# A graph network of four layers on eight cores: the order of calls on four engines, written anew

## The chip, the cores and the metric

The kernel runs on all 8 cores of one Trainium2 chip (cores 0 to 3 are one die, 4 to 7 the other). Each core works on its own sixteen of the 128 graphs and no core waits for another. The metric is the time on the device of the slowest core, in microseconds (us); the times below are medians of runs. Engines: TensorE (PE, its weight load PEld), ScalarE (ACT), VectorE (DVE), GpSimd (POOL) and SyncE (SP), which here only issues transfers.

## What is computed

128 graphs of 128 nodes with 256 features each (float32) go through four layers. Each layer is `x = x + layer(relu(layernorm(x)))`, and all use one adjacency matrix `adj`. Cut to what matters:

```
# layer 0: MLP, dense attention, MLP, masked attention
o = relu(h @ mlp1 + b1);  o = elu(gat(o, None, W_fc, a_fc)) + o
o = relu(o @ mlp2 + b2);  o = elu(gat(o, adj, W_hand, a_hand)) + o;  x += relu(o)
# gat(v): g = v @ W;  e = leaky_relu(g @ a[:F] + (g @ a[F:]).T);  masked where adj == 0
#         elu(softmax(e) @ g)
# layer 1: four heads of such an attention, elu;          x += heads
# layer 2: four heads, q k^T / 8 masked by adj, softmax, times v, then @ wo.T + bo
# layer 3: e = leaky_relu((h @ W1) @ (h @ W2).T), masked; x += relu(softmax(e) @ (h @ W3))
```

## The kernel before

A core's sixteen graphs are eight units u = 0 to 7 of two graphs. Every tile of a unit is 128 partitions by 512 or 256 numbers. A float32 product is made as three products of split operands (a high part and the small rest: hi·hi, hi·lo, lo·hi; lines L407, L408, L409), so most values pass through a pair of calls `..._hi` on ScalarE and `..._lo` on VectorE before TensorE can use them. Transposes on TensorE are L418.

The work of one unit is a chain of short functions, each on one engine and each written as a call `name(u, ...)`. In layer 0: `a_stats` (DVE), `a_rstd` (POOL), `a_normalise` (DVE), `xt` (PE), `xt_hi` (ACT), `xt_lo` (DVE), `m1(u, j)` (PE, then ACT), `m1_hi`, `m1_lo`, `h1(u, g)` (PE, then ACT), `dots`, `diag` (DVE), `s1` (PE), `lrelu` (ACT), `less_max` (DVE), `exp` (ACT), `inverse` (DVE), `norm` (POOL), `p` (PE, the transpose of the softmax), `pt` (ACT), `v1` (PE), `e1`, `elu_u`, `e2`, `elu_f` (the elu, ACT and DVE in turn), `out1_hi`, `out1_lo`, `m2` (PE, then ACT), `m2_hi`, `m2_lo`, `h2`, and so on through the second attention to `y0`, which adds to x. Layers 1 and 2 go alike with names that begin with `b_` (`b_stats`, `b_rstd`, `b_normalise`, `bx`, `bx_hi`, `bx_lo`, `f_l1`, `nodes`, `qk`, `s_l1`, `s_l2`, `b_exp`, `b_inverse`, `b_norm`, `bp`, `b_pt`, `v_l1`, `v_l2`, `y_l2`), layer 3 with names that end in `_c`. `weight_hi(0, i)` (ACT, L719) and `weight_lo(0, i)` (DVE, L960) split the weights, i = 6 and 7 the second MLP weight, 8 the hand weight; the transfers of these three end in one semaphore. Beside these chains GpSimd has three functions on whole 128x512 tiles that are wanted only much later: `x1_less_1` (L1321), `out_bias` (L1329), `c_whole` (L1341). `warm` is a block of products without use at the start.

What sets the order is one list of calls per engine, written out by hand and run once from top to bottom: 316 calls on TensorE (from L687), 407 on ScalarE (from L906), 436 on VectorE (from L1224), 112 on GpSimd (from L1348). Work of several units is interleaved in each. Between engines there are only semaphores: a call waits for its inputs, for the previous user of its PSUM bank (`claim`, by the table `BANK_JOBS`, eight banks) and for the last reader of its SBUF page (`room`, by `PAGE_TILES`, 53 pages). Within an engine a call that waits holds up every later one. SyncE issues all loads in a fixed order at the start (x of unit 0, first MLP weight, x1, W_fc, x2, second MLP weight, adj, hand weight, x3, the rest) and stores `out[u]` as each unit ends.

The lists have for instance, on TensorE and on ScalarE:

```
warm(0, 0); xt(0); warm(0, 1); m1(0, 0); m1(0, 1); xt(1); m1(1, 0); m1(1, 1); h1(0, 0); ...
weight_hi(0, 0); weight_hi(0, 1); xt_hi(0); m1(0, 0); m1_hi(0, 0); weight_hi(0, 2); xt_hi(1); ...
```

Of the kernel before, what the change touches and what calls it, by code (L numbers as in the profile page):

```python
# [104 lines left out]
def gnn_stack_kernel(nc, ins, out):  # L105
# [17 lines left out]
    with ctx:  # L123
# [220 lines left out]
        with nc.Block() as block:  # L344
# [44 lines left out]
            def _(pe):  # L389
# [312 lines left out]
                v_l1(4); qk(3, "2k"); nodes(3, 2); s_l2(3); m2(6, 0); p(7, 0); y0(5); m2(6, 1); v1(7, 0); h_c(1); bx(4, 2); v1(7, 1)
                bx(5, 1); bp(3, 2, 0); h2(6); bp(3, 2, 1); f_l1(5); qk(4, "2k"); v_l2(3); m2(7, 0); s_l1(5, 0); s_l1(5, 1); s2(6); y_l2(3)
                nodes(5, 1); qk(4, "2q"); m2(7, 1); p(6, 1); bp(5, 1, 0); x_c(2); bp(5, 1, 1); v2(6); v_l1(5); x_c(3); h_c(2); y0(6)
                s_l2(4); g_c(1); h2(7); g_c(2); bx(6, 1); s_c(0); nodes(4, 2); f_l1(6); s2(7); nodes(6, 1); bp(4, 2, 0); bp(4, 2, 1)
                bx(5, 2); s_l1(6, 0); s_l1(6, 1); v_l2(4); s_c(1); g_c(3); p(7, 1); s_c(2); v2(7); bp(6, 1, 0); y_l2(4); bp(6, 1, 1)
                nodes(5, 2); v_l1(6); qk(5, "2q"); y0(7); qk(5, "2k"); p_c(0); x_c(4); p_c(1); p_c(2); s_l2(5); bx(6, 2); g_c(4); bx(7, 1)
                qk(6, "2k"); qk(6, "2q"); bp(5, 2, 0); f_l1(7); bp(5, 2, 1); s_l2(6); v_l2(5); y_c(0); s_l1(7, 0); s_l1(7, 1); y_c(1)
                nodes(7, 1); y_c(2); bp(6, 2, 0); y_l2(5); nodes(6, 2); bp(6, 2, 1); bp(7, 1, 0); s_c(3); bp(7, 1, 1); v_l2(6); v_l1(7)
# [697 lines left out]
```

## Time and profile before

| what | value |
|---|---|
| median of 3 runs | 350.01 us (349.89 to 350.13) |
| profiled execution, its own time | 350.37 us |
| its span on the slowest core (core 6) | 348.6 us |
| spans of the eight cores | 346.7 to 348.6 us |
| granted TensorE clock, mean of each core | 0.996 to 1.000 |
| PE / PEld / DVE / ACT / POOL busy | 94% / 85% / 82% / 75% / 33% |
| instructions PE / DVE / ACT / POOL | 2520 / 779 / 776 / 154 |

The profiled execution took 1.8 us more than the span of its slowest core; that is what lies before the first and behind the last instruction. The profiled run is 0.36 us above the median. In the views, a line number is that of the kernel, "out<-in" names the written and read tiles without their numbers, and a number in square brackets is the time that the engine sat idle before the row, with the instruction that ended it.

### The profile page before, as it was taken

The page shows a single profiled execution, that of the slowest core. Times are in us where ns is not written, and L with a number is a line of the kernel's source. Part 1 is how long each engine was busy: PE and PEld are TensorE (multiplying, and loading weights), DVE is VectorE, ACT ScalarE, POOL GpSimd, SP SyncE. Part 2 cuts the span into 40 slices and gives each one's busy share as a digit, 9 for nine tenths or more (in the row PEclk, how much of TensorE's full clock was granted, in tenths as well). Part 3 has the DMA queues.
Part 4 walks back from the last instruction along what each step waited for, and adds up shares of the span by engine and source line. Part 5 has one row for each costly group of instructions (what it writes and reads, how often), then busy time and mean ns, then how long its engine had stood idle before and what let it go on. Part 6 is the DMA issues. An engine that isn't in the chain of part 4 may idle for free. (4 is left out here: it accounts for less than half of the span.)

```text
span 348.6 us, 7616 instructions; the slowest of 8 cores (346.7 to 348.6 us)
## 1 busy us (share of the span) xinstructions
PE 326.5 (94%) x2520; PEld 296.1 (85%) x2520; DVE 286.4 (82%) x779; ACT 262.5 (75%) x776; POOL 115.7 (33%) x154
## 2 busy tenths in 40 slices
PE   6799989999899999999999999989999999998995
PEld 5787978999699898898898799979988998987874
DVE  5788989999998889997998979997995885774342
ACT  3757966889857999889956898679579979835633
POOL 2131030212404153622514324533355432831530
PEclk9999999999999999999999999999999999999999
DMA  7997000000000000000000000000000000200002
GB/s 166 274 230 244 3 0 3 0 2 1 2 1 2 0 4 0 3 2 1 2 1 2 1 2 0 3 1 2 2 0 4 0 2 2 91 2 33 0 30 92
DMA packets 5510, 10.53 MB, mean 30 GB/s; under 512 B 736, under 2 KB 864, under 8 KB 5472
## 3 DMA queue, kind: packets, MB, share of 16 engines
q1 hardware_dynamic: 5472, 10.04, 10.2%
q8 instruction: 21, 0.34, 0.5%
q14 instruction: 17, 0.14, 0.1%
HBM read 7.94 MB, written 2.10 MB: 29 GB/s over the span
## 5 line engine op out<-in xcount | busy, mean ns | idle before, releaser
L1316 POOL TENSOR_TENSOR page<-page,stat 128x512 f32<-128x512 f32 x32 | 35.3, 1106 | 66.6 <-DVE stat L1161 36.7
L418 PE MATMUL bank<-ident,page 128*128 128x128 f32 x336 | 49.7, 276 | 6.8 <-DVE page L1024 3.0
L418 PEld LDWEIGHTS bank<-ident,page 128*128 128x128 f32 x336 | 38.2, 141 | 13.1 <-DVE page L1024 4.6
L407 PE MATMUL bank<-page_f32r,mlp_w_hi 128*128 128x256 f32 x128 | 38.0, 297 | 2.8 <-DVE page_f32r L1040 2.8
L1291 POOL TENSOR_TENSOR stat<-stat,eps_t 128x2 f32<-128x2 f32 x32 | 9.4, 293 | 85.1 <-DVE stat L1019 85.1
L408 PE MATMUL bank<-page_f32r,mlp_w_hi 128*128 128x256 f32 x128 | 36.1, 282 | 0.0
L409 PE MATMUL bank<-page_f32r,mlp_w_lo 128*128 128x256 f32 x128 | 36.1, 282 | 0.0
L1024 DVE TENSOR_SCALAR page<-x,stat 128x256 f32<-128x256 f32 x64 | 28.5, 489 | 6.0 <-POOL stat L1293 5.9
L1306 POOL TENSOR_TENSOR page<-page,stat 128x256 f32<-128x256 f32 x16 | 10.7, 671 | 57.5 <-DVE stat L1081 57.5
L407 PEld LDWEIGHTS bank<-page_f32r,mlp_w_hi 128*128 128x128 f32 x128 | 24.4, 191 | 3.6 <-DVE page_f32r L1040 3.2
L407 PE MATMUL bank<-fc_w_hi,page_f32r 128*128 128x512 f32 x64 | 26.1, 409 | 0.0
L1293 POOL TENSOR_TENSOR stat<-stat,pow_t 128x2 f32<-128x2 f32 x32 | 25.2, 789 | 2.5
L839 ACT ACTIVATE page<-bank,stat 128x128 f32<-128x128 f32 x64 | 22.7, 381 | 4.5 <-DVE stat L1156 4.4
L409 PE MATMUL bank<-fc_w_hi,page_f32r 128*128 128x512 f32 x64 | 25.0, 391 | 0.0
L408 PE MATMUL bank<-fc_w_lo,page_f32r 128*128 128x512 f32 x64 | 25.0, 391 | 0.0
L839 ACT ACTIVATE page<-page,stat 128x128 f32<-128x128 f32 x64 | 24.9, 409 | 0.0
L408 PEld LDWEIGHTS bank<-page_f32r,mlp_w_hi 128*128 128x128 f32 x128 | 24.4, 191 | 0.1
L409 PEld LDWEIGHTS bank<-page_f32r,mlp_w_lo 128*128 128x128 f32 x128 | 24.4, 191 | 0.0
L1015 DVE BATCH_NORM_STATS2 stat<-x 128x6 f32<-128x256 f32 x64 | 23.7, 412 | 0.8 <-DMA x<-in_x 0.5
L1065 DVE SCALAR_TENSOR_TENSOR page<-page,fc_a 128x512 f32<-128x512 f32 x32 | 22.4, 737 | 0.9 <-ACT page L744 0.9
L847 ACT ACTIVATE page<-bank 128x512 f32<-128x512 f32 x32 | 18.9, 605 | 3.2 <-PE bank L418 3.2
L1099 DVE SCALAR_TENSOR_TENSOR page<-page 128x512 f32<-128x512 f32 x24 | 18.8, 789 | 0.1
(210 smaller groups left out, 1144.4 us busy)
## 6 DMA issues: line engine op xcount, KB each, us to landing
x<-in_x SPq DMA_DIRECT2D x8, 256.0 KB, 11.0
out<-x SPq DMA_DIRECT2D x8, 256.0 KB, 2.0
page<-in_w_mlp SPq DMA_DIRECT2D x4, 256.0 KB, 6.9
page<-in_w_fc SPq DMA_DIRECT2D x4, 256.0 KB, 7.4
fc_a<-in_a_fc SPq DMA_DIRECT2D x1, 512.0 KB, 10.7
rows<-in_rows SPq DMA_DIRECT2D x1, 512.0 KB, 13.1
page<-in_w_hand SPq DMA_DIRECT2D x1, 256.0 KB, 10.2
page<-in_w_l1T SPq DMA_DIRECT2D x1, 256.0 KB, 13.5
```

What stands on the lines that cost most here:

```text
L407: nc.tensor.matmul(psum, lhs[0], rhs[0], start=start, stop=False)
L408: nc.tensor.matmul(psum, lhs[0], rhs[1], start=False, stop=False)
L409: return nc.tensor.matmul(psum, lhs[1], rhs[0], start=False, stop=stop)
L418: last = nc.tensor.transpose(psum[:, i * P:(i + 1) * P], s, ident[:, :])
L839: last = nc.scalar.activation(z[:, h * N:(h + 1) * N], src[:, h * N:(h + 1) * N], ACT.Exp, bias=row_max(u)[:, g * HEADS + h:g * HEADS + h ...
L847: nc.scalar.activation(tile(f"bpt{l}", u, g), bank(f"{l}p", u, g)[:, :], ACT.Copy).then_inc(J[f"{l}p"].taken, 1)
L1015: last = nc.vector.bn_stats(st[:, g, :], src[:, g, :])
L1024: last = nc.vector.tensor_scalar(xn[:, g, :], src[:, g, :], mv[:, g, 0:1], rs[:, g:g + 1], ALU.subtract, ALU.mult)
L1065: last = nc.vector.scalar_tensor_tensor(out=unused[:, 0:a.shape[2]], in0=h, scalar=1.0, in1=a[:, k, :], op0=ALU.mult, op1=ALU.mult, accum_ ...
L1099: nc.vector.scalar_tensor_tensor(out=dst, in0=tile("e", u, k), scalar=-1.0, in1=rest, op0=ALU.add, op1=ALU.add).then_inc(elu_step("f", u, ...
L1293: return nc.gpsimd.tensor_tensor(rs, ve, pow_t[:, :], ALU.pow)
L1316: nc.gpsimd.tensor_tensor(z, z, spread(row_inv(u)[:, g * HEADS:(g + 1) * HEADS]), ALU.mult).then_inc(S[f"b{l}_norm"], 1)
```

## The change

The four lists are written in another order: 156 of the 316 places of TensorE's list hold another call, 282 of 407 on ScalarE, 292 of 436 on VectorE, 71 of 112 on GpSimd. Each list holds the same calls as before. The tables of banks and pages, the functions, their waits and the list of SyncE are untouched. Most calls move by one to five places within the same stretch of work. Two lines of each of three lists (VectorE's list is one line longer where it stands in the file, since TensorE's and ScalarE's break in other places: line numbers of VectorE and GpSimd functions are one higher in the new file):

```
-                warm(0, 0); xt(0); warm(0, 1); m1(0, 0); m1(0, 1); xt(1); m1(1, 0); m1(1, 1); h1(0, 0); h1(0, 1); xt(2); h1(1, 0); xt(3)
+                warm(0, 0); warm(0, 1); xt(0); m1(0, 0); m1(0, 1); xt(1); m1(1, 0); m1(1, 1); h1(0, 0); h1(0, 1); xt(2); h1(1, 0); xt(3)
...
-                h1(2, 0); p(1, 0); xt(4); h2(0); v1(1, 0); v1(1, 1); xt(5); h1(2, 1); h1(3, 0); s2(0); h1(3, 1); m2(1, 0); s1(2); p(0, 1)
+                p(1, 0); xt(4); h1(2, 0); v1(1, 0); v1(1, 1); h2(0); h1(2, 1); xt(5); h1(3, 0); s2(0); h1(3, 1); m2(1, 0); s1(2); p(0, 1)
...
-                m1_hi(0, 1); weight_hi(0, 4); weight_hi(0, 5); m1(1, 0); m1_hi(1, 0); m1(1, 1); m1_hi(1, 1); h1(0, 0); weight_hi(0, 6)
+                m1_hi(0, 1); weight_hi(0, 4); weight_hi(0, 5); m1(1, 0); m1_hi(1, 0); m1(1, 1); weight_hi(0, 6); m1_hi(1, 1)
+                weight_hi(0, 7); h1(0, 0); weight_hi(0, 8); h1(0, 1); h1(1, 0); lrelu(0, 0); xt_hi(2); exp(0, 0); weight_hi(0, 9); xt_hi(3)
...
-                a_rstd(0); a_rstd(1); a_rstd(2); a_rstd(3); norm(0, 0); a_rstd(4); a_rstd(5); norm(1, 0); norm(0, 1); a_rstd(6); norm(2, 0)
+                a_rstd(0); a_rstd(1); a_rstd(2); a_rstd(3); a_rstd(4); norm(0, 0); norm(1, 0); a_rstd(5); a_rstd(6); norm(0, 1); norm(2, 0)
```

What stands on the engines at three places. First ScalarE at the start of the kernel, between the relu of m1(1,1) (L733, page33) and the copies of h1(0,0) and h1(0,1) (L744, pages 37 and 40); L719 splits the second MLP weight (pages 7 and 8) and the hand weight (page 9), L739 is m1_hi(1,1):

```order
 L733 ACTIVATE page33<-bank5,vectors 128x256 x2
+L719 ACTIVATE mlp2_w_hi<-page7 128x512
 L739 ACTIVATE page35_f32r_84<-page33 128x512
+L719 ACTIVATE mlp2_w_hi<-page8 128x512
 L744 ACTIVATE page37<-bank6 128x512
-L719 ACTIVATE mlp2_w_hi<-page7 128x512
+L719 ACTIVATE hand_w_hi<-page9 128x512
 L744 ACTIVATE page40<-bank7 128x512
```

The three splits that followed the first copy of h1 now stand among and ahead of m1_hi(1,1) and the copies.

Second, GpSimd and TensorE where the softmax of unit 1 is normalised and transposed (28 to 61 us). GpSimd before: norm(0,0) is page38, norm(1,0) page49, norm(0,1) page35, and each pair L1291, L1293 is one a_rstd.

```order
L1306 TENSOR_TENSOR page38<-page38,stat0 128x256
L1291 TENSOR_TENSOR stat4<-stat4,eps_t 128x2
L1293 TENSOR_TENSOR stat4<-stat4,pow_t 128x2
L1291 TENSOR_TENSOR stat5<-stat5,eps_t 128x2
L1293 TENSOR_TENSOR stat5<-stat5,pow_t 128x2
L1306 TENSOR_TENSOR page49<-page49,stat1 128x256
L1306 TENSOR_TENSOR page35<-page35,stat0 128x256
```

The same calls on GpSimd now (its line numbers are one higher), with a_rstd(6) between:

```order
L1292 TENSOR_TENSOR stat4<-stat4,eps_t 128x2
L1294 TENSOR_TENSOR stat4<-stat4,pow_t 128x2
L1307 TENSOR_TENSOR page38<-page38,stat0 128x256
L1307 TENSOR_TENSOR page49<-page49,stat1 128x256
L1292 TENSOR_TENSOR stat5<-stat5,eps_t 128x2
L1294 TENSOR_TENSOR stat5<-stat5,pow_t 128x2
L1292 TENSOR_TENSOR stat6<-stat6,eps_t 128x2
L1294 TENSOR_TENSOR stat6<-stat6,pow_t 128x2
L1307 TENSOR_TENSOR page35<-page35,stat0 128x256
```

norm(1,0) moved ahead of a_rstd(5). TensorE at that place, behind the last product of m2(0,1) (bank5) and ahead of h1(2,0) (bank7):

```order
 L409 MATMUL bank5<-page5_f32r_54,mlp2_w_lo 128x256
+L418 MATMUL bank3<-ident,page49 128x128 x2
+L418 MATMUL bank2<-ident,page43 128x128 x4
 L407 MATMUL bank7<-fc_w_hi,page2_f32r_51 128x512
 L408 MATMUL bank7<-fc_w_lo,page2_f32r_51 128x512
```

p(1,0) (bank3) and xt(4) (bank2) moved ahead of h1(2,0).

Third, VectorE between y0(5) (x5<-bank1,x5) and b_normalise(5,1) (page40), near 225 us. Before: b_normalise(4,2) is page48, L1161 and L1165 are b_inverse(3,2,0), L1087 and L1089 are elu_u(7,0).

```order
L1114 SCALAR_TENSOR_TENSOR x5<-bank1,x5 128x512
L1015 BN_STATS stat5<-x5 128x6 x2
L1017 MEMSET carrier 128x1
L1019 BN_AGGR stat5<-stat5 128x2 x2
L1024 TENSOR_SCALAR page48<-x4,stat4 128x256 x2
L1161 RECIPROCAL stat3<-stat3 128x4
L1165 TENSOR_SCALAR stat3<-stat3,has_edge 128x4
L1087 TENSOR_SCALAR page15<-page15 128x512
L1089 SCALAR_TENSOR_TENSOR page13<-bank4,page13 128x512
L1024 TENSOR_SCALAR page40<-x5,stat5 128x256 x2
```

The same place on VectorE now:

```order
L1115 SCALAR_TENSOR_TENSOR x5<-bank1,x5 128x512
L1157 TENSOR_REDUCE stat3<-bank0 128x4
L1016 BN_STATS stat5<-x5 128x6 x2
L1018 MEMSET carrier 128x1
L1020 BN_AGGR stat5<-stat5 128x2 x2
L1157 TENSOR_REDUCE stat3<-bank6 128x4
L1181 TENSOR_TENSOR page36<-bank2,rows 128x512
L1162 RECIPROCAL stat3<-stat3 128x4
L1166 TENSOR_SCALAR stat3<-stat3,has_edge 128x4
L1025 TENSOR_SCALAR page40<-x5,stat5 128x256 x2
L1025 TENSOR_SCALAR page48<-x4,stat4 128x256 x2
```

b_normalise(5,1) moved ahead of b_normalise(4,2) and elu_u(7,0); b_max2 (L1157) and v_bias (L1181) of unit 3, which stood ahead of y0(5), now stand behind it.

Some further moves that the next part names: on VectorE m2_lo(2) stands ahead of dots(4,0,0) and elu_f(1,2) in place of behind them, on TensorE v1(2,1) and s2(1) stand between p(3,0) and v1(3,0), and p(7,0) stands ahead of nodes(3,2), s_l2(3) and m2(6,0) in place of behind them, with exp(7,0), inverse(7,0) and norm(7,0) earlier on their engines. From v_l1(7) on, unit 7's calls stand in the old order on every engine.

## Rows read from the trace of the kernel before

**Rows 1.** The page: engine, busy us, share of the span, instructions.

```profile
PE 326.5 (94%) x2520; PEld 296.1 (85%) x2520; DVE 286.4 (82%) x779; ACT 262.5 (75%) x776; POOL 115.7 (33%) x154
```

**Rows 2.** Busy us (and instructions) by stage; then PEclk, DMA share, GB/s.

```profile
0.00:40.00 40.00, 33.49 (x212) 30.03 (x213) 31.53 (x106) 25.26 (x53) 7.10 (x21) 1.00 0.76 200
40.00:100.00 60.00, 56.32 (x400) 51.46 (x398) 57.22 (x153) 47.69 (x125) 13.42 (x16) 1.00 0.01 1
100.00:303.00 203.00, 197.99 (x1609) 180.62 (x1609) 175.94 (x463) 168.54 (x533) 81.18 (x98) 1.00 0.02 5
303.00:348.60 45.60, 38.65 (x310) 33.96 (x304) 21.72 (x60) 21.00 (x67) 13.96 (x20) 0.98 0.09 32
```

**Rows 3.** Waits of TensorE, 0 to 40 us: us in total, times, longest.

```profile
PE bank L407 <- DVE page_f32r L1040: 2.8, 2, 1.7
PE bank L481 <- POOL pow_t L1285: 1.9, 1, 1.9
PE bank L418 <- DVE page L1024: 1.7, 2, 1.0
```

**Rows 4.** Waits of TensorE, 40 to 100 us.

```profile
PE bank L407 <- DVE page_f32r L1110: 1.7, 1, 1.7
PE bank L418 <- POOL page L1306: 1.4, 1, 1.4
PE bank L519 <- ACT page L765: 0.5, 1, 0.5
```

**Rows 5.** Waits of VectorE, 40 to 100 us.

```profile
DVE page L1065 <- ACT page L800: 1.3, 1, 1.3
DVE page_f32r L1130 <- ACT page_f32r L806: 0.8, 1, 0.8
```

**Rows 6.** Waits of TensorE, 100 to 303 us.

```profile
PE bank L545 <- DVE page L1072: 1.6, 3, 0.8
PE bank L418 <- DVE page L1024: 1.2, 2, 0.8
PE bank L445 <- DVE page_f32r L1130: 0.5, 1, 0.5
PE bank L418 <- POOL page L1316: 0.5, 1, 0.5
PE bank L418 <- POOL page L1306: 0.4, 1, 0.4
PE bank L584 <- DVE row_pair L1148: 0.3, 1, 0.3
PE bank L599 <- ACT page L847: 0.2, 1, 0.2
```

**Rows 7.** Timeline of SyncE: start us, us, engine, line, operation.

```profile
10.01 0.45 SPq L354 DMA_DIRECT2D page<-in_w_hand  x1
```

**Rows 8.** The page's DMA issues: KB each, us from issue to landing.

```profile
page<-in_w_hand SPq DMA_DIRECT2D x1, 256.0 KB, 10.2
```

**Rows 9.** Timeline of ScalarE, 18 to 22 us.

```profile
18.59 0.63 ACT L739 ACTIVATE page_f32r<-page 128x512 fp32r<-128x512 f32 x1
20.46 0.60 ACT L744 ACTIVATE page<-bank 128x512 f32<-128x512 f32 x1 [1.24 <-PE bank L409]
20.96 0.62 ACT L719 ACTIVATE mlp_w_hi<-page 128x512 fp32r<-128x512 f32 x1
```

**Rows 10.** Timeline of GpSimd, 44 to 48 us.

```profile
44.36 0.33 POOL L1291 TENSOR_TENSOR stat<-stat,eps_t 128x2 f32<-128x2 f32 x1 [12.20 <-DVE stat L1019]
44.77 1.94 POOL L1293 TENSOR_TENSOR stat<-stat,pow_t 128x2 f32<-128x2 f32 x1
46.68 0.61 POOL L1306 TENSOR_TENSOR page<-page,stat 128x256 f32<-128x256 f32 x1
```

**Rows 11.** The line of the dots: duration ns least/median/most, starts.

```profile
L1065 DVE SCALAR_TENSOR_TENSOR page<-page,fc_a x32: 658/685/1522, 22.2 to 204.7; 128x512 f32<-128x512 f32 x32
```

**Rows 12.** Timeline of GpSimd, 90 to 96 us.

```profile
90.22 2.49 POOL L1316 TENSOR_TENSOR page<-page,stat 128x512 f32<-128x512 f32 x2 [4.60 <-DVE stat L1161]
92.67 1.48 POOL L1321 TENSOR_TENSOR x<-x,minus 128x512 f32<-128x512 f32 x1
```

More of the change, by code:

```diff
@@ L702, in _ @@
[L702 to L709, printed above, removed]
@@ L714, in _ @@
+                nodes(7, 2); g_c(6); bp(7, 2, 0); bp(7, 2, 1); y_c(4); v_l2(7); s_c(5); y_l2(7); s_c(6); p_c(5); h_c(5); h_c(6); x_c(7)
+                y_c(5); p_c(6); g_c(7); s_c(7); h_c(7); y_c(6); p_c(7); y_c(7)
             @block.scalar
@@ L1231, in _ @@
-                dots(2, 0, 1); elu_f(1, 1); out1_lo(1, 0); less_max(0, 1); weight_lo(0, 13); xt_lo(4); inverse(0, 1); diag(2, 0)
-                out1_lo(1, 1); dots(3, 0, 0); a_normalise(6); dots(3, 0, 1); less_max(2, 0); diag(3, 0); m2_lo(1); weight_lo(0, 14)
-                inverse(2, 0); elu_u(0, 2); xt_lo(5); elu_f(0, 2); xt_lo(6); less_max(3, 0); dots(1, 1, 0); y0(0); inverse(3, 0)
-                b_stats(0, 1); elu_u(2, 0); dots(1, 1, 1); b_normalise(0, 1); diag(1, 1); elu_u(2, 1); bx_lo(0, 1); elu_f(2, 0)
@@ new lines, in _ @@
+                b_inverse(0, 1, 0); a_normalise(7); m2_lo(2); elu_f(3, 1); m1_lo(5, 0); b_inverse(0, 1, 1); dots(4, 0, 0); out1_lo(3, 1)
+                dots(4, 0, 1); dots(2, 1, 0); diag(4, 0); dots(2, 1, 1); elu_f(1, 2); m1_lo(5, 1); diag(2, 1); elu(0); y0(1); b_stats(0, 2)
+                b_stats(1, 1); less_max(2, 1); less_max(4, 0); b_normalise(0, 2); b_normalise(1, 1); m2_lo(3); inverse(2, 1); inverse(4, 0)
+                xt_lo(7); bx_lo(1, 1); bx_lo(0, 2); dots(3, 1, 0); f_split(1); dots(3, 1, 1); rows_2(1); diag(3, 1); rows_3(1)
@@ new lines, in _ @@
+                less_max(4, 1); b_less_max(3, 0); inverse(4, 1); b_less_max(3, 1); elu(2); b_stats(2, 2); dots(6, 0, 0); b_inverse(3, 1, 0)
+                b_normalise(2, 2); elu_u(5, 0); b_inverse(3, 1, 1); elu_u(4, 2); heads_lo(1); elu_f(5, 0); elu_f(4, 2); elu_u(5, 1)
+                bx_lo(2, 2); elu_f(5, 1); y_l2(1); y0(4); x_c_lo(0); out1_lo(5, 0); dots(6, 0, 1); out1_lo(5, 1); elu(3); c_stats(1)
+                b_stats(3, 2); b_stats(4, 1); b_max2(2, 0); diag(6, 0); b_max2(2, 1); b_normalise(4, 1); m2_lo(5); b_inverse(2, 2, 0)
@@ new lines, in _ @@
+                out1_lo(6, 0); inverse(7, 0); elu_f(5, 2); elu(4); elu_f(6, 1); b_stats(4, 2); out1_lo(6, 1); y0(5); b_max2(3, 0)
+                b_stats(5, 1); b_max2(3, 1); v_bias(3); b_inverse(3, 2, 0); b_normalise(5, 1); b_normalise(4, 2); elu_u(7, 0)
+                b_inverse(3, 2, 1); bx_lo(5, 1); m2_lo(6); elu_f(7, 0); bx_lo(4, 2); f_split(5); elu_u(7, 1); out1_lo(7, 0); dots(6, 1, 0)
+                rows_2(5); dots(6, 1, 1); rows_3(5); elu_f(7, 1); diag(6, 1); heads_lo(3); b_less_max(5, 0); b_less_max(5, 1)
@@ new lines, in _ @@
+                less_max(6, 1); c_normalise(2); out1_lo(7, 1); b_inverse(5, 1, 0); y_l2(3); inverse(6, 1); b_inverse(5, 1, 1); c_stats(3)
+                m2_lo(7); c_normalise(3); x_c_lo(2); elu_u(6, 2); elu(5); elu_f(6, 2); b_stats(5, 2); y0(6); x_c_lo(3); b_stats(6, 1)
+                b_max2(4, 0); b_max2(4, 1); b_normalise(6, 1); dots(7, 1, 0); b_inverse(4, 2, 0); dots(7, 1, 1); bx_lo(6, 1); diag(7, 1)
+                b_normalise(5, 2); b_inverse(4, 2, 1); f_split(6); v_bias(4); rows_2(6); less_max(7, 1); rows_3(6); inverse(7, 1)
```

218 lines of the change are left out of this document (106 added, 112 removed).

## The prediction

> **What bounds the kernel now.** Read the busy shares first: TensorE is busy for 94% of the span [rows 1], so the whole kernel has 22 us of TensorE idle time to give. The table by stages says where it lies and who is the second in each stage [rows 2]. From 0 to 40 us TensorE is idle for 6.5 us while weights arrive. From 40 to 100 us it is idle for 3.7 us, and VectorE is nearly as full (57.2 of 60.0, idle 2.8). From 100 to 303 us it is idle for 5.0 us, and VectorE has 27 us of slack. After 303 us only unit 7 is left to start its last two layers, and its chain (last product of layer 1, elu, normalisation, queries, scores, softmax, and layer 3 in the same way) takes 45.6 us with 7.0 us of TensorE idle; the work of the other units fills the gaps of that chain. The clock is granted at 1.00 in the first three stages and at 0.98 in the last.
>
> Then read what TensorE waits for in each stage. Ahead of 40 us [rows 3] the waits are for split inputs and normalised inputs. From 40 to 100 us there are three [rows 4]: p(1,0) for its softmax from GpSimd, 1.4; h2(2) for m2_lo(2), 1.7; v1(3,0) for pt(3,0), 0.5. What VectorE itself waits for in that stage is in [rows 5]. From 100 to 303 us ten single waits make 4.7 us, a mean of 0.47 [rows 6]. A new order can win these few microseconds and no more.
>
> **The change part by part.** Each engine keeps the same calls, with the same tiles and the same waits; the busy times stay (TensorE 326.5 [rows 1]). Only idle time can move. I sum stage by stage against the profiled execution, 350.37, which is 0.36 above the median 350.01.
>
> Start, 0 to 40 us. ScalarE's split of the second MLP weight now stands ahead of m1_hi(1,1) and of h1(0,0), and that of the hand weight ahead of h1(0,1). These splits wait for one transfer group, whose last part is issued at 10.01 us [rows 7] and lands 10.2 us later [rows 8], so at 20.2. Before, m1_hi(1,1) ran at 18.59 and h1(0,0), the first of its kind, at 20.46 [rows 9]. Now they come after 20.2 and after one and two splits of 0.62 [rows 9]: m1_hi(1,1) near 20.8, so 2.2 late, and h1(0,0) 1.5 late. Of that, TensorE feels only what its own queue doesn't cover: h1(0,0), h1(0,1) and xt(2) stand between and take 6 us, and their results are wanted again when VectorE forms the dots. xt(3) and s1(0) come about 0.5 later. The second warm-up block ahead of xt(0) costs nothing, since xt_hi(0) waits for the weight splits in front of it; one more split ahead of xt_hi(1) lengthens the 1.7 that m1(1,0) waits for xt_lo(1) (L1040) [rows 3] by 0.3. Against these 0.8 stand the statistics of unit 3, now called earlier, which take about 0.2 from the 0.7 that xt(3) waits (the smaller part of the 1.7 for L1024 in [rows 3]). Ends: nothing (all covered, the waits of [rows 3] stay as they are) and +2.2 (nothing covered). I take **+0.6**, nearer the covered end, as VectorE was idle 8.5 us in this stage [rows 2].
>
> 40 to 100 us. On GpSimd norm(1,0) moves ahead of a_rstd(5). Before, it started at 46.68, behind 0.33 and 1.94 of a_rstd(5) that began at 44.36 [rows 10], and p(1,0) waited 1.4 for it. In the new order norm(1,0) starts when inverse(1,0) is there, over 2 us earlier, while TensorE's p(1,0) moves ahead of h1(2,0) (three microseconds of products that then cover pt(1,0)). That wait goes. m2_lo(2) moves forward on VectorE past four and a half microseconds of other work, h2(2) moves 1.2 forward, and its 1.7 goes. Between pt(3,0) and v1(3,0) now stand v1(2,1) and s2(1), about 1.7 us of products: the 0.5 goes. Together 3.6 of waits. But in this stage TensorE can't gain more than VectorE does, because both carry the same chain from dots to out1_lo, and VectorE has only 2.8 of idle [rows 2]. Of this the 1.3 ahead of dots(0,1,0) [rows 5], which waits for the page that h2(0) fills, goes with the earlier p(1,0) and with elu_u(1,0) and elu_f(1,0) called ahead of the dots. The 0.8 of bx_lo(0,1) for bx_hi(0,1) [rows 5] I keep, since on ScalarE lrelu(1,1) and exp(1,1) now stand ahead of bx_hi(0,1); of the rest of the 2.8, 0.7, I count 0.5. So the stage gives **-1.8**; its ends are 0 (every wait comes back at the next VectorE call) and -2.8 (VectorE never idle).
>
> 100 to 303 us. Here VectorE has slack, and an earlier producer helps. bx(5,1) waits for b_normalise(5,1), which now stands ahead of b_normalise(4,2) and elu_u(7,0). bp(0,2,1) and bx(3,1) get the same treatment (b_norm and b_rstd earlier); s_l1(4,0) and s2(5) get one small product ahead; p(7,0) moves four microseconds of TensorE work forward with norm(7,0), inverse(7,0) and exp(7,0) ahead of it; f_l1(5) waits for bx_lo(5,1), which moves 2.9 forward while f_l1(5) moves 2.0. From [rows 6] these seven are: L545 0.4 of the 1.6, L418 behind L1024 1.2, L445 0.5, L418 behind L1316 0.5, L418 behind L1306 0.4, L584 0.3, so 3.3. The other 1.2 of L545 (s2(4), s2(7)) and L599's 0.2 keep their surroundings and stay. What comes back: with every call nearer to its producer, nine calls lose most of their margin (y0(1), y0(2), p(3,1), p(5,1), bp(4,1,1), x_c(2), m2(7,1), v_l1(5), bp(6,2,0)). Which of them turn into waits the rows don't show. I count a third of them at the mean wait of this stage: 3 x 0.47 = +1.4 [rows 6]. The stage gives -3.3 + 1.4, about **-2.0** with the unrounded waits (3.36 and 1.4); ends 0 and -3.4.
>
> 303 us to the end: from v_l1(7) on, the calls of unit 7 keep their order on all four engines, and what is moved among units 4, 5 and 6 (s_c, y_c, h_c) lies in the gaps. **0**; the cover of these moved calls is TensorE's idle time of 7.0 in the stage [rows 2]; if one of them stood in front of a late call of unit 7, it would cost its own products, less than a mean wait of 0.5.
>
> Sum: +0.6 -1.8 -2.0 + 0 = -3.2. Profiled 350.37 - 3.2 = 347.2; less 0.36, **346.8**.
>
> **The rivals.** *R1, nothing comes back.* The new order leaves every producer in time: start +0.3, middle -2.8, late -3.4, so -5.9 and 344.1. For it speaks that the seven late waits are single and short; against it that nine margins shrink at the same time.
>
> *R2, the chain of unit 7 decides.* From h2(7) at about 253 us on, the order on TensorE is nearly the old one, and in 252 us of earlier work a gain only helps if unit 7 and the units before it all come forward together. If the new small waits equal the old ones, the time stays: -0.3, 349.7. For it: nine margins shrink for seven waits that go. Against it: TensorE is 97 to 98% busy up to 303 us [rows 2], so idle removed in front does reach unit 7.
>
> *R3, VectorE and GpSimd block each other, and the new places do it more often: slower.* The dots of 128x512 take 685 ns in the median and 1522 at most [rows 11]. The long ones in the trace lie where GpSimd works on 128x512 tiles: 2.49 us from 90.22 and 1.48 from 92.67 [rows 12]. The change moves some twenty GpSimd calls on whole 128x512 tiles (x1_less_1, out_bias, c_whole) by 2 to 10 us, and their new neighbours can't be known from durations, as a mean duration holds the blocking of the old places. One blocked VectorE operation costs 1522 - 685 = 0.84. Ahead of a product that is already without margin, each such hit is a TensorE wait. The time passes the old one from the fourth hit on (3.2 / 0.84 = 3.8); with five it is 5 x 0.84 - 3.2 = +1.0, 351.0. From 40 to 100 us, where VectorE is full, every hit counts. Against it: hits that exist now go away as well, and from 100 us on VectorE has 27 us of slack.
>
> The Trainium skill ("SBUF — State Buffer", Who interferes with whom) says that VectorE with two inputs in SBUF and GpSimd reading SBUF share one port pair under an exclusive lock: whoever starts first holds it for the whole instruction and the other fully blocks. The trace agrees with the direction (685 against 1522 ns).
>
> That the change doesn't do what it says is excluded: the lists hold the same calls as before, only in other places.
>
> **How the numbers follow.** The forecast, with its own range of 345.0 to 349.0, gets 0.57; R1 0.12; R2 0.15; R3 0.16. Range: 344.3 (half of R1 in it) to 350.6 (all of R2, the foot of R3), which leaves out about 0.06 and 0.14. 0.2% is 0.7 us, about what a measurement of this kernel can tell from no change. Faster by more: 0.57 + 0.12 + 0.03 of R2 = 0.72. Within it: 0.11 of R2. Slower: 0.16 + 0.01 = 0.17.
>
> **What the profile of the changed kernel would show.** Start: m1_hi(1,1) after 20.2 us, xt(3) half a microsecond later. Middle: no wait of p(1,0) on GpSimd's softmax, none of h2(2) on m2_lo(2), TensorE idle of 40 to 100 us near 1.9 and VectorE's near 1.0. Late: TensorE idle of the stage to v_l1(7) near 3.0 in place of 5.0, with new single waits under 0.6 at some of the nine calls. End: v_l1(7) near 300.4 and about 45 us from there to the end. R1 would show v_l1(7) near 297.7; R3 more VectorE operations over 1.2 us and a larger VectorE sum than 286.4. The prediction is wrong if the start alone costs over 2 us, if new waits over 1 us stand on TensorE after 100 us, or if the last 45 us change.

## The result and the profile after

| | median, us | to the kernel before, runs of the same chips | profiled execution | its slowest span |
|---|---|---|---|---|
| before | 350.01, later 350.4 to 351.4 | | 350.37 | 348.6 |
| changed | 348.73 (348.44 to 349.26, 7 runs) | 0.9936 (0.9914 to 0.9958) | 348.94 | 346.3 |

The changed kernel is 0.64% faster, about 2.2 us by the ratio (0.0064 x 350.4; its interval is 1.5 to 3.0 us), where 3.2 us were forecast. Against 350.01, the median from which the forecast counted, the difference is only 1.3 us. The profiled span fell by 2.3 us. A few executions of the kernel before, not of the others, took 374 to 385 us, with a granted clock of 0.82 to 0.94 on one die; the ratios leave them out.

The busy shares and the stages after, to be laid beside [rows 1] and [rows 2] (columns as there; the last stage is cut at the shorter span, and the slowest core is now core 2):

```profile
PE 326.7 (94%) x2520; PEld 297.3 (86%) x2520; DVE 288.8 (83%) x779; ACT 262.5 (76%) x776; POOL 115.7 (33%) x154
```

```profile
0.00:40.00 40.00, 34.04 (x212) 30.55 (x213) 32.30 (x107) 25.05 (x54) 8.46 (x21) 1.00 0.73 200
40.00:100.00 60.00, 58.08 (x409) 52.82 (x407) 58.52 (x157) 48.78 (x128) 12.17 (x16) 1.00 0.01 1
100.00:303.00 203.00, 198.57 (x1623) 182.00 (x1622) 178.29 (x465) 168.06 (x531) 82.16 (x100) 1.00 0.02 5
303.00:346.30 43.30, 36.04 (x284) 31.88 (x282) 19.72 (x53) 20.64 (x65) 12.92 (x17) 0.98 0.08 31
```

TensorE, ScalarE and GpSimd work as long as before. VectorE works 2.4 us longer (288.8 for 286.4), with the same 779 instructions: some of them last longer. There are not more of the very long ones: 10 VectorE operations took over 1.2 us, where 11 did before. TensorE's idle time from 40 to 100 us fell from 3.7 to 1.9 us, from 100 to 303 us from 5.0 to 4.4 us.

Windows of a fixed length hold other calls in each kernel. A cleaner measure is the distance between the starts of the same calls of TensorE, chosen so that the same set of calls lies between them in both orders. The three starts, from TensorE's timeline of the changed kernel (m2(0,0), h1(5,0), v_l1(7)):

```profile
40.35 0.34 PE L407 MATMUL bank<-page_f32r,mlp_w_hi 128*128 128x256 f32 x1
...
100.64 0.50 PE L407 MATMUL bank<-fc_w_hi,page_f32r 128*128 128x512 f32 x1
...
301.36 0.32 PE L599 MATMUL bank<-page 128*128 128x64 f32 x1
```

and of the kernel before:

```profile
40.26 0.28 PE L407 MATMUL bank<-page_f32r,mlp_w_hi 128*128 128x256 f32 x1
...
101.56 0.40 PE L407 MATMUL bank<-fc_w_hi,page_f32r 128*128 128x512 f32 x1
...
303.60 0.43 PE L599 MATMUL bank<-page 128*128 128x64 f32 x2
```

| TensorE, us | before | changed | forecast for the difference |
|---|---|---|---|
| to m2(0,0), the slowest of eight cores | 40.3 | 40.4 | +0.6 |
| m2(0,0) to h1(5,0) | 61.3 | 60.1 to 60.3 | -1.8 |
| h1(5,0) to v_l1(7) | 202.0 | 200.7 | -2.0 |
| v_l1(7) to y_c(7) | 40.7 | 40.6 | 0 |

On the eight cores of a run the last two distances agree within 0.2 us, the second within 0.3 but for three cores of all runs, so they resolve smaller differences than the whole time does. From here on "early" is the second row, "late" the third.

Each distance can be split into the time that TensorE sat idle in it and the rest, in which it worked (medians of the eight cores):

| TensorE, us | before | changed | difference |
|---|---|---|---|
| early, idle | 3.67 | 1.92 | -1.75 |
| early, at work | 57.6 | 58.4 | +0.7 |
| late, idle | 5.03 | 4.43 | -0.60 |
| late, at work | 197.0 | 196.3 | -0.7 |

The same calls lie between the marks, yet the time at work isn't the same.

What TensorE waits for after, 40 to 100 and 100 to 303 us (compare [rows 4] and [rows 6]; the functions of VectorE and GpSimd have line numbers one higher):

```profile
PE bank L407 <- DVE page_f32r L1106: 1.2, 1, 1.2
PE bank L519 <- DVE page L1090: 0.3, 1, 0.3
PE bank L545 <- DVE page L1073: 0.2, 1, 0.2
PE bank L407 <- DVE page_f32r L1047: 0.2, 1, 0.2
```

```profile
PE bank L545 <- DVE page L1073: 1.7, 2, 1.0
PE bank L445 <- DVE page_f32r L1131: 1.2, 2, 0.9
PE bank L418 <- DVE page L1025: 1.2, 3, 0.6
PE bank L407 <- DVE page_f32r L1131: 0.3, 1, 0.3
```

The three waits of [rows 4] are gone but for the 0.3 of v1(3,0); in their place m2(3,1) waits 1.2 for out1_lo(3,1) (L1106). Late, all waits for GpSimd and ScalarE are gone, and those for VectorE have grown: s2(4) 0.96 (0.40 before), s2(5) 0.73 (0.39), f_l1(6) 0.93 (new), bx(5,1) 0.55 (0.83), bx(4,1) 0.44 (new). s2(7), which was to keep its 0.8, lost it to f_l1(6) just ahead of it.

Five of these waits have a long VectorE operation right in front that lies beside one of GpSimd's three late-wanted functions. VectorE ahead of f_l1(6), with the second dots of a pair taking 1.49 us where its like takes 0.42:

```profile
253.26 0.42 DVE L1066 SCALAR_TENSOR_TENSOR page<-page,rows 128x256 f32<-128x256 f32 x1
253.60 0.08 DVE L1066 DVE_READ_ACCUMULATOR page<-page,rows 128x1 f32 x1
253.60 1.49 DVE L1066 SCALAR_TENSOR_TENSOR page<-page,rows 128x256 f32<-128x256 f32 x1
```

and GpSimd at the same time, c_whole(2), which ends at 254.81 and the dots 0.28 behind it:

```profile
253.53 1.28 POOL L1342 TENSOR_TENSOR page<-page_f32r 128x512 f32<-128x512 f32 x1
```

Ahead of m2(3,1) it is x1_less_1(0) that runs when out1_lo(3,1) starts, which then takes 1.51 us for its usual 0.68:

```profile
94.19 1.48 POOL L1322 TENSOR_TENSOR x<-x,minus 128x512 f32<-128x512 f32 x1
```

```profile
94.71 1.51 DVE L1106 TENSOR_TENSOR page_f32r<-page,page_f32r 128x512 fp32r<-128x512 f32 x1
```

The other three are c_whole(0) on diag(6,0) ahead of bx(4,1), out_bias(2) on diag(5,1) (1.02 over its median) ahead of s2(5), c_whole(1) on b_inverse(3,2,0) ahead of bx(5,1). The largest wait, that of s2(4), has two slow dots in front beside another function, b_norm. Taking every VectorE operation against the median of its form, the excess that lies on the three functions is 6.1 us before and 8.4 us after.

### The profile page after: what moved, and what is told of

Its sections match the earlier page's. It is cut to its first block and busy times, and to the rows that moved or that the text cites. A ratio compares the mean times of both kernels' runs of the same rounds, so it can differ in the third digit from the quotient of the medians.

```text
span 346.3 us, 7616 instructions; the slowest of 8 cores (344.7 to 346.3 us)
## 1 busy us (share of the span) xinstructions
PE 326.7 (94%) x2520; PEld 297.3 (86%) x2520; DVE 288.8 (83%) x779; ACT 262.5 (76%) x776; POOL 115.7 (33%) x154
## 5 line engine op out<-in xcount | busy, mean ns | idle before, releaser
L1317 POOL TENSOR_TENSOR page<-page,stat 128x512 f32<-128x512 f32 x32 | 34.5, 1080 | 61.2 <-DVE stat L1162 31.8
L1025 DVE TENSOR_SCALAR page<-x,stat 128x256 f32<-128x256 f32 x64 | 29.2, 499 | 3.1 <-POOL stat L1294 3.1
L1294 POOL TENSOR_TENSOR stat<-stat,pow_t 128x2 f32<-128x2 f32 x32 | 26.2, 819 | 2.5
L1066 DVE SCALAR_TENSOR_TENSOR page<-page,fc_a 128x512 f32<-128x512 f32 x32 | 21.5, 709 | 0.2 <-ACT page L744 0.2
L1100 DVE SCALAR_TENSOR_TENSOR page<-page 128x512 f32<-128x512 f32 x24 | 17.2, 722 | 0.5 <-ACT page L778 0.5
```

The lines of the kernel that those rows point to most:

```text
L1025: last = nc.vector.tensor_scalar(xn[:, g, :], src[:, g, :], mv[:, g, 0:1], rs[:, g:g + 1], ALU.subtract, ALU.mult)
L1066: last = nc.vector.scalar_tensor_tensor(out=unused[:, 0:a.shape[2]], in0=h, scalar=1.0, in1=a[:, k, :], op0=ALU.mult, op1=ALU.mult, accum_ ...
L1100: nc.vector.scalar_tensor_tensor(out=dst, in0=tile("e", u, k), scalar=-1.0, in1=rest, op0=ALU.add, op1=ALU.add).then_inc(elu_step("f", u, ...
L1294: return nc.gpsimd.tensor_tensor(rs, ve, pow_t[:, :], ALU.pow)
L1317: nc.gpsimd.tensor_tensor(z, z, spread(row_inv(u)[:, g * HEADS:(g + 1) * HEADS]), ALU.mult).then_inc(S[f"b{l}_norm"], 1)
```

## The experiments

**The two middle stages apart.** The lists are cut at calls ahead of which every engine has the same set in both orders (h1(5,0) on TensorE and ScalarE, xt_lo(7) on VectorE, norm(4,0) on GpSimd), and joined from the two kernels. TensorE's list of early_new against the changed kernel, at the cut:

```
-                h1(4, 0); h1(4, 1); bp(0, 1, 0); h2(2); m2(3, 0); bp(0, 1, 1); m2(3, 1); xt(7); v_l1(0); y0(1); h1(5, 0); s2(2); s1(4)
-                h1(5, 1); bx(0, 2); bx(1, 1); h2(3); p(2, 1); p(4, 0); f_l1(1); qk(0, "2q"); nodes(1, 1); s2(3); s_l1(1, 0); s_l1(1, 1)
+                h1(4, 0); h1(4, 1); bp(0, 1, 0); h2(2); m2(3, 0); bp(0, 1, 1); m2(3, 1); xt(7); v_l1(0); y0(1); h1(5, 0); s1(4); s2(2)
+                h1(5, 1); bx(0, 2); bx(1, 1); h2(3); p(4, 0); p(2, 1); f_l1(1); nodes(1, 1); qk(0, "2q"); s2(3); s_l1(1, 0); s_l1(1, 1)
```

> The new lists up to about 100 us (h1(5,0) on TensorE), the old ones from there on. Theory A, the two middle stages give separately what the two traces show between fixed calls (m2(0,0) to h1(5,0): 61.3 us before, 60.2 after; h1(5,0) to v_l1(7): 202.0 before, 200.8 after): 1.1 us faster than the kernel before, about 349.2 on a base of 350.3, and h1(5,0) 60.2 us after m2(0,0). Rival B, the gain of the early stage is only kept if the later lists are shifted with it: the time of the kernel before within 0.3 us, with the old waits of 100 to 303 us longer than they were. The recorded forecast would have it at 1.2 us faster (+0.6 - 1.8), so it can't be told from A by the sum but by h1(5,0) (59.5 us after m2(0,0)).

> The old lists up to about 100 us, the new ones from there on. Theory A: 1.2 us faster than the kernel before, and h1(5,0) to v_l1(7) takes 200.8 us; the same TensorE waits over 0.4 us as in the changed kernel: s2(4), bx(4,1), s2(5), bx(5,1), f_l1(6). Rival B: the late lists give under 0.5 us without the early ones. The recorded forecast had 2.0 us for this stage.

early_new: 350.1, ratio 0.9986 (0.9975 to 0.9996); early 60.1 to 60.3, late 202.3. late_new: 349.83, ratio 0.9979 (0.9966 to 0.9993); early 61.3, late 200.9. Each part keeps the distance that it has in the full kernels, within 0.3 us. Against the forecast of -1.8 and -2.0, early is worth 1.0 to 1.1 and late 1.1 to 1.3.

By the times the agreement is weaker. early_new is 0.5 us faster than the kernel before (0.1 to 0.9) where A expected 1.1, late_new 0.7 (0.2 to 1.2) where A expected 1.2; together that is less than the 2.2 of the full change, within the intervals. B has the late waits longer in early_new; they are the same to 0.1 us as in the kernel before. But its late distance is 0.3 us longer (202.3 for 202.0), so a small part of what B expects isn't excluded.

One core of late_new needed 62.8 us for the early distance. It is the slowest core of that execution, and it is the clock: its row has a granted clock of 0.76 behind a piece in which TensorE was idle for 1.7 of 5 us.

```profile
90.00:95.00 5.00, 3.28 (x22) 2.67 (x20) 5.00 (x8) 4.32 (x9) 3.70 (x3) 1.00 0.01 3
95.00:102.00 7.00, 7.00 (x47) 7.00 (x48) 5.98 (x20) 2.96 (x6) 0.00 (x0) 0.76 0.00 1
```

**The start.** ScalarE's list of start_old against the changed kernel (VectorE's and TensorE's first calls are put back alike):

```
-                m1_hi(0, 1); weight_hi(0, 4); weight_hi(0, 5); m1(1, 0); m1_hi(1, 0); m1(1, 1); weight_hi(0, 6); m1_hi(1, 1)
-                weight_hi(0, 7); h1(0, 0); weight_hi(0, 8); h1(0, 1); h1(1, 0); lrelu(0, 0); xt_hi(2); exp(0, 0); weight_hi(0, 9); xt_hi(3)
+                m1_hi(0, 1); weight_hi(0, 4); weight_hi(0, 5); m1(1, 0); m1_hi(1, 0); m1(1, 1); m1_hi(1, 1); h1(0, 0); weight_hi(0, 6)
+                h1(0, 1); xt_hi(2); weight_hi(0, 7); h1(1, 0); weight_hi(0, 8); lrelu(0, 0); exp(0, 0); weight_hi(0, 9); xt_hi(3)
```

> The changed kernel with the old order of the first 28 us (the splits of the second MLP weight and of the hand weight behind h1(0,0) again, one warm-up block behind xt(0)). Theory A: the new start costs nothing, since the first 40 us end with the arrival of weights and x, which vary from core to core by more than 1 us; so within 0.3 us of the changed kernel. Rival, the recorded step: 0.6 us faster than the changed kernel, as the start no longer waits for the hand weight.

> The kernel of the run beside it with the old order of the first 28 us. Over all kernels so far m2(0,0) starts on average at 39.5 us behind the old start and at 40.0 behind the new one. Theory, the recorded step (+0.6 for the splits that wait for the hand weight ahead of m1_hi(1,1) and h1(0,0)): 0.4 to 0.7 us faster than the same kernel with the new start. Rival, the arrival of the loads sets the slowest core's start whatever the order: within 0.3 us.

start_old: 348.96, ratio 0.9957 (0.9942 to 0.9972), where the changed kernel had 0.9936. best_start_old: 344.17, ratio 0.9823, beside 344.14 and 0.9813 for the same kernel with the new start. No difference can be told from the times: A holds, the recorded step doesn't show, and of the second pair the rival (within 0.3 us) holds. The traces do show a difference: m2(0,0) starts on average at 39.9 us behind the new start (seven kernels, 56 cores) and at 39.5 behind the old one (seven kernels, 56 cores), and the early distance is 0.2 to 0.3 us shorter with the old start. On the slowest core of each kernel, which sets the time, the means are 40.7 and 40.4. ScalarE's timeline of the changed kernel has the wait that the prediction named:

```profile
17.72 0.84 ACT L733 ACTIVATE page<-bank,vectors 128x256 f32<-128x256 f32 x2
20.74 0.63 ACT L719 ACTIVATE mlp_w_hi<-page 128x512 fp32r<-128x512 f32 x1 [2.18 <-DMA page<-in_w_hand]
21.28 0.61 ACT L739 ACTIVATE page_f32r<-page 128x512 fp32r<-128x512 f32 x1
```

ScalarE sits idle for 2.18 us ahead of the split, for the hand weight, and m1_hi(1,1) (L739) behind it starts at 21.28, 2.7 us later than in [rows 9].

But the 0.4 us at m2(0,0) goes with something else, TensorE's clock. In 25 of the 56 cores behind the new start the granted clock of the first 40 us is 0.96, and m2(0,0) starts at 40.4 in their mean; in the other 31, at full clock, it starts at 39.5, exactly where it starts in the 54 full-clock cores behind the old start (39.5; two cores have the low clock there). Core 1 of the changed kernel is one of the 25:

```profile
12.00:14.00 2.00, 0.39 (x4) 0.15 (x2) 1.69 (x3) 2.00 (x6) 0.00 (x0) 1.00 1.03 360
14.00:16.00 2.00, 1.65 (x10) 1.65 (x11) 1.90 (x4) 1.97 (x4) 0.00 (x0) 0.74 1.06 322
16.00:18.00 2.00, 2.00 (x11) 2.00 (x11) 1.78 (x7) 1.13 (x4) 0.60 (x2) 0.50 1.07 326
18.00:20.00 2.00, 2.00 (x13) 1.78 (x13) 1.52 (x6) 1.32 (x4) 0.64 (x1) 0.91 0.80 185
```

From 12 to 14 us TensorE had been idle for 1.6 of 2 us, waiting for xt_lo(1); then the clock falls to 0.50, the lower of its two levels. All fast runs say the same: behind the new start 159 of 344 cores have a mean clock of 0.996 or less over the whole kernel, behind the old start, the kernel before left out, 40 of 368. In the changed kernel such cores take 1.0 us longer than its others (346.3 for 345.4). What in the new start brings the low clock wasn't tried by itself. The place of the second warm-up block is the likely cause, not a shown one: in the old order it stands behind xt(0) and fills the time up to m1(0,0); with both blocks ahead of xt(0), TensorE of core 1 is idle there for 1.6 us.

**Only GpSimd's late-wanted calls moved.**

```
-                norm(3, 0); b_rstd(0, 1); norm(1, 1); a_rstd(7); b_norm(0, 1, 0); b_norm(0, 1, 1); x1_less_1(0); b_rstd(0, 2); b_rstd(1, 1)
+                norm(3, 0); b_rstd(0, 1); norm(1, 1); x1_less_1(0); a_rstd(7); b_norm(0, 1, 0); b_norm(0, 1, 1); b_rstd(0, 2); b_rstd(1, 1)
...
-                b_norm(4, 1, 0); norm(5, 1); x1_less_1(4); b_norm(4, 1, 1); norm(7, 0); b_rstd(4, 2); rstd_c(2); b_rstd(5, 1); c_whole(1)
+                norm(5, 1); x1_less_1(4); b_norm(4, 1, 1); c_whole(0); norm(7, 0); b_rstd(4, 2); rstd_c(2); c_whole(1); b_rstd(5, 1)
```

> The changed kernel with six GpSimd calls on whole 128x512 tiles moved in GpSimd's list alone: x1_less_1(0) behind norm(1,1), out_bias(1) ahead of b_rstd(2,2), out_bias(2) behind b_norm(3,1,1), c_whole(0) behind b_norm(4,1,1), c_whole(1) ahead of b_rstd(5,1), c_whole(2) behind rstd_c(3). In the changed kernel each of them lies on a VectorE operation that takes 0.7 to 1.1 us longer than its median right ahead of a TensorE wait: m2(3,1) 1.20, bx(4,1) 0.44, s2(5) 0.73, bx(5,1) 0.55, f_l1(6) 0.93. Theory C, blocked VectorE operations are what gives the gain back: these waits shrink by 2 to 3 us together and the kernel is 1.5 to 2.5 us faster than the changed one (about 346.5). Rival D, the order itself has no margin there: the waits come back at the next call, within 0.4 us of the changed kernel.

345.28, ratio 0.985 (0.9833 to 0.9866): 3.5 us faster than the changed kernel by the medians, 3.0 by the ratios, more than the 1.5 to 2.5 that C expected, and D falls. The waits from 100 to 303 us:

```profile
PE bank L545 <- DVE page L1073: 1.0, 1, 1.0
PE bank L445 <- DVE page_f32r L1131: 0.4, 1, 0.4
PE bank L407 <- DVE page_f32r L1131: 0.2, 1, 0.2
PE bank L418 <- DVE page L1025: 0.2, 1, 0.2
```

s2(5), bx(5,1) and bx(4,1) no longer wait, f_l1(6) waits 0.4, and s2(4) is left with 1.0. Late takes 197.5 us (200.7), early 59.9. Of the 3.2 us won late, 2.5 are idle time of TensorE; for the other 0.7 it works less, and C has no account of them. VectorE's sum is 284.7 us, 4.1 less, on 779 instructions as ever.

> The changed kernel with one of the six GpSimd calls moved, c_whole(2) behind rstd_c(3). Theory C, each blocked operation has its own wait: f_l1(6) waits 0.37 in place of 0.93 and h1(5,0) to v_l1(7) takes 200.1 us in place of 200.7, the other waits stay. Rival: 200.7, as s2(7) behind it waits in its place.

```
-                b_rstd(6, 1); b_rstd(5, 2); c_whole(2); b_norm(4, 2, 0); b_norm(4, 2, 1); norm(7, 1); out_bias(4); b_norm(6, 1, 0)
+                c_whole(2); b_rstd(6, 1); b_rstd(5, 2); b_norm(4, 2, 0); b_norm(4, 2, 1); norm(7, 1); out_bias(4); b_norm(6, 1, 0)
```

One call: late 200.1 to 200.2, f_l1(6) waits 0.37 (the L1131 line of its waits):

```profile
PE bank L445 <- DVE page_f32r L1131: 0.6, 2, 0.4
```

0.93 - 0.37 = 0.56 went from the wait and 0.5 to 0.6 from the distance; 348.31, ratio 0.9928 (0.9909 to 0.9947). This run also speaks against another account of the six moves, that GpSimd's urgent calls gain by them: c_whole(2) moved ahead of b_rstd(6,1), on which f_l1(6) depends, and f_l1(6) still waits less.

> The kernel before with six GpSimd calls moved in GpSimd's list alone: x1_less_1(0) behind b_rstd(0,1), out_bias(0) behind b_norm(1,1,1), out_bias(1) behind b_rstd(2,1), x1_less_1(4) behind norm(5,1), c_whole(1) behind b_rstd(4,2), x1_less_1(6) behind b_norm(6,1,1). In the trace of before they lie on dots(4,0,0), elu_u(4,0), b_normalise(3,1), rows_3(4), elu_u(7,0) and dots(7,1,0). Theory C: the waits of h2(2) 1.7, bx(3,1) 0.4, s_l1(4,0) 0.35, bx(5,1) 0.8, f_l1(5) 0.5 and s2(7) 0.8 go or shrink; 2 to 3.5 us faster than the kernel before, so more than the four rewritten lists gave. Rival E, the moved calls find other VectorE operations to block, or the old order waits elsewhere: under 1 us.

```
-                norm(4, 0); norm(2, 1); x1_less_1(1); b_norm(1, 1, 0); norm(3, 1); b_norm(1, 1, 1); b_norm(0, 2, 0); out_bias(0)
-                b_norm(0, 2, 1); b_rstd(1, 2); b_rstd(2, 1); rstd_c(0); x1_less_1(2); norm(5, 0); b_rstd(3, 1); out_bias(1); b_norm(2, 1, 0)
+                norm(4, 0); norm(2, 1); x1_less_1(1); b_norm(1, 1, 0); norm(3, 1); b_norm(1, 1, 1); out_bias(0); b_norm(0, 2, 0)
+                b_norm(0, 2, 1); b_rstd(1, 2); b_rstd(2, 1); out_bias(1); rstd_c(0); x1_less_1(2); norm(5, 0); b_rstd(3, 1); b_norm(2, 1, 0)
```

348.84, ratio 0.993 (0.9905 to 0.9955): 2.4 us, within what C expected and as much as the rewriting of all four lists gave; early 60.5, late 200.2. h2(2) waits 0.9 where it waited 1.7, s_l1(4,0) and bx(3,1) not at all, s2(7) 0.15. But bx(2,1), which didn't wait before, now waits 0.8: out_bias(1) has found another victim, and E is right for this one call.

**The calls without their work.** These two kernels leave out part of the computation (the text below says which), so their output is wrong; they serve for timing alone.

```
-                    nc.gpsimd.tensor_tensor(tile("cw", u), tile("cin", u, 0), tile("cin", u, 1), ALU.add).then_inc(S["c_whole"], 1)
+                    nc.gpsimd.tensor_tensor(tile("cw", u)[:, 0:2], tile("cin", u, 0)[:, 0:2], tile("cin", u, 1)[:, 0:2], ALU.add).then_inc(S["c_whole"], 1)
```

> The kernel before, with the 24 calls of x1_less_1, out_bias and c_whole on GpSimd cut to one or two columns each (layer 3's scores are then the product of h @ W1 with itself, and the subtraction of 1 and the bias of layer 2 are left out; what GpSimd signals stays). It shows what the kernel before would take if these calls never held up VectorE. Theory C: VectorE's sum falls by 6.1 us (the excess that lies on these calls in the trace of before), the wait of h2(2), 1.7 us, and those of bx(3,1), s_l1(4,0), bx(5,1) and s2(7) go or shrink, and the kernel is 2.5 to 3.5 us faster, about 347.5. Rival D: within 0.7 us of the kernel before.

> The changed kernel with the same 24 calls cut to one or two columns. Theory C: VectorE's sum falls by 8.4 us, TensorE's waits in 100 to 303 us fall from 4.4 to under 2 us, and the kernel is about 3.5 us faster than the changed one, close to the kernel with six calls moved (345.3). If the recorded sum was right but for the blocked operations, the distance to the cut kernel before should be nearer to 3.2 us than the 2.2 of the full kernels.

| | median | ratio | early | late | VectorE busy |
|---|---|---|---|---|---|
| before_small | 346.74 | 0.9877 (0.9845 to 0.991) | 60.5 | 198.5 | 280.4 |
| after_small | 343.38 | 0.9795 (0.9761 to 0.9828) | 59.4 | 196.0 | 280.5 |

VectorE's sum falls by 6.0 us in the one and by 8.3 us in the other, the excess of 6.1 and 8.4 that was read from the traces. The times fall by more than C had: 4.3 us by the ratio for before_small (2.5 to 3.5 expected), and 5.4 us below the changed kernel for after_small (about 3.5 expected). Blocking isn't all that these edits take away: GpSimd itself is busy for 90.2 and 90.6 us in place of 115.7, and one of TensorE's waits for GpSimd (L1316 in [rows 6]) is gone too.

The two orders now differ by 346.74 - 343.38 = 3.4 us, where the forecast had 3.2. That the numbers meet is luck: early the orders differ by 1.1 us as in the full kernels, not 1.8, and late by 2.5 in place of 1.3, not 2.0. Of these 2.5, 1.1 are idle time of TensorE and 1.3 are time at work.

**One call of the 71 on GpSimd.**

```
-                a_rstd(0); a_rstd(1); a_rstd(2); a_rstd(3); norm(0, 0); a_rstd(4); a_rstd(5); norm(1, 0); norm(0, 1); a_rstd(6); norm(2, 0)
+                a_rstd(0); a_rstd(1); a_rstd(2); a_rstd(3); norm(0, 0); a_rstd(4); norm(1, 0); a_rstd(5); norm(0, 1); a_rstd(6); norm(2, 0)
```

> The kernel before with one call moved: norm(1,0) ahead of a_rstd(5) in GpSimd's list. Theory F, the step of the record (the wait of p(1,0), 1.39 us, goes, and the idle time of VectorE ahead of dots(0,1,0), 1.3 us, with it): m2(0,0) to h1(5,0) takes 60.0 us in place of 61.3. Rival G, the stage is carried by VectorE's own work, so that what p(1,0) wins is waited for again at the next calls (h2(0), v1(1,0), h2(2)): 61.0 us or more, and the time as before.

349.04, ratio 0.9956 (0.9939 to 0.9974). Early takes 59.8 us on six cores, 60.4 and 61.3 on the two others; late 202.0 to 202.1. On the core with 61.3 the granted clock was 0.84 from 95 to 102 us; for the 60.4, at full clock, no cause was found. The wait of p(1,0) is gone:

```profile
45.02 0.70 POOL L1306 TENSOR_TENSOR page<-page,stat 128x256 f32<-128x256 f32 x1 [11.73 <-DVE stat L1081]
45.69 0.24 POOL L1291 TENSOR_TENSOR stat<-stat,eps_t 128x2 f32<-128x2 f32 x1
```

norm(1,0) follows inverse(1,0) (L1081) at once, ahead of a_rstd(5); compare [rows 10]. F holds: this one move gives 1.5 us, more than the whole new order of the stage (1.0 to 1.2). The rest of it takes some of that back. TensorE's idle time in the stage is 2.28 us, 0.4 more than in the changed kernel, but it is at work for 57.5 us where the changed kernel needs 58.4.

**What is left.**

```
-                v_bias(1); m1_lo(7, 0); b_inverse(2, 1, 1); rows_2(3); dots(4, 1, 0); dots(4, 1, 1); diag(4, 1); rows_3(3); m1_lo(7, 1)
+                v_bias(1); b_inverse(2, 1, 1); rows_2(3); dots(4, 1, 0); dots(4, 1, 1); diag(4, 1); m1_lo(7, 0); rows_3(3); m1_lo(7, 1)
```

> The changed kernel with the six moved calls, and b_norm(1,2,1) ahead of b_norm(2,1,1). The two lie back to back on the first dots of unit 4 (both operations 0.84 us over their median), ahead of the largest wait that is left, s2(4) 0.96. b_inverse(1,2,1) is done 1.3 us before b_inverse(2,1,1), so the first b_norm then lies on m1_lo(7,0) and only the second on the dots. Theory C: 0.3 to 0.8 us faster than with the six alone, about 344.8; with s2(4) waiting 0.2 to 0.6. Rival: the same time, since m1_lo(7,0) is then blocked ahead of the same dots.

> The changed kernel with the six moved GpSimd calls and b_norm(1,2,1) first, and two calls moved on VectorE: m1_lo(7,0) behind diag(4,1), bx_lo(6,1) ahead of dots(7,1,1). They stand ahead of the two largest waits that are left, s2(4) 0.60 and f_l1(6) 0.39. Expected: both waits under 0.2, h1(5,0) to v_l1(7) 196.3 us in place of 197.2, about 344.4. Rival: s2(7), which follows diag(7,1), waits for what f_l1(6) gains, then 196.7.

pool_moved2: 345.15, ratio 0.983 (0.9798 to 0.9861), late 197.2, s2(4) 0.60. In one interval with pool_moved by the time, 0.3 us by the distance, so C just holds. best: 344.14, ratio 0.9813 (0.9789 to 0.9838), late 196.4. Its waits from 100 to 303 us are these two:

```profile
PE bank L584 <- DVE row_pair L1149: 0.2, 1, 0.2
PE bank L418 <- DVE page L1025: 0.2, 1, 0.2
```

s2(4) and f_l1(6) wait no more, and the rival (196.7) falls. This is the fastest full kernel of the study: 1.9% faster than the kernel before, three times the gain of the change.

## Why the forecast had the direction and not the size

The sign was right, and 348.7 lies in the forecast's own range of 345.0 to 349.0, but 1.9 us above its 346.8; of the gain of 3.2 us, 2.2 came by the ratio. What failed most is the late step, and in it the term for what comes back. By the steps of the sum:

- *Start, +0.6.* The wait of ScalarE stands where it was forecast (the row with 2.18 us), but the cost at m2(0,0) isn't its doing. The +0.4 in the mean of the cores (0.3 on the slowest) is gone once the cores with a low clock are left out. The prediction said of the second warm-up block ahead of xt(0) that it costs nothing, and had no term for the clock. The late splits may be behind another 0.2 to 0.3 us, by which the early distance is longer than with the old start. So the size was nearly right by luck. In the times of two pairs of kernels it can't be told from nothing.
- *Middle, -1.8.* Measured -1.1. TensorE's idle time fell by 1.75 us, as forecast. The step that failed is "Only idle time can move": between the same calls TensorE is at work for 0.7 us longer. Of the two terms of the 1.8, the first, 1.3 for norm(1,0) and p(1,0), was right (1.5 by itself). The second, 0.5, gave nothing on top: the stage gave 0.4 less than the one moved call gave alone. Blocking doesn't explain this. x1_less_1(0) costs h2(2) 0.8 in the old order and m2(3,1) 0.8 in the new one, and without it the orders differ by 1.1 again. With the start put back (start_old) the new middle takes 60.0 us, so 0.2 to 0.3 of the missing 0.7 belong to the start.
- *Late, -2.0.* Measured -1.3, and only 0.6 of that is idle time; for 0.7 TensorE is at work less, which no step of the sum had. Of seven waits that were to go, five went (bp(0,2,1), bx(3,1), s_l1(4,0), p(7,0), f_l1(5)); s2(5) grew and bx(5,1) stayed at two thirds. The term that failed is the one for what comes back, 1.4 for three of nine calls at the mean wait. The idle time of the stage is 4.4 us after, where that step left 3.0, so 2.8 came back (3.4 - 0.6); waits of up to 0.96 stand where at most 0.6 was expected, and none of the nine named calls is among them. Most stand where VectorE was blocked. Moving six of GpSimd's calls away took 2.5 us of this idle time.
- *Tail, 0.* -0.1, as said.
- *R3* had the mechanism and the price per hit (0.84: out1_lo takes 1.51 for 0.68) and the right doubt, that a mean duration holds the blocking of the old places. Of its two signs the larger VectorE sum came, more operations over 1.2 us did not. It was weighed as a reason for a slower kernel only. It acted inside the likeliest case: 2.3 us more VectorE time on these calls (8.4 for 6.1). Without the work of these calls the new order gains 1.2 us more late, a rough estimate of what reached TensorE, since those kernels also relieve GpSimd. That belonged in the sum, as a term.

As the Trainium skill ("SBUF — State Buffer", Who interferes with whom) has it, VectorE operations with at most one SBUF input outside its two-port modes don't contend with GpSimd. The trace agrees: c_stats(2), statistics of one tile, takes its usual 1.0 us at 206.23 in the changed kernel while x1_less_1(4) runs from 206.18 to 207.22. Such operations are places for the moved calls: in pool_moved, c_whole(1) runs from 217.66 to 218.95 beside statistics and reductions that all take their usual time. Not every move found one: c_whole(0), at 206.85, still slows two operations of elu_u from 0.42 to 0.9 us.

Not settled: why TensorE is at work for 0.7 us more early and 0.7 us less late, on the same calls. Early, part of it can be seen in hand-overs between calls (from s2(1) to the next call 0.72 us where it took 0.36, wait left out; s1(3) 0.54 for 0.25). Which neighbours cost more was read, not tried.
